# Attention with two layer norms: blocks of four steps, whole second products, smaller gathers and a new layout of the side work

## The diff under test

The tensor and scalar engines go over the steps in blocks of four. In a block the scores and shifted scores are interleaved one by one, and the second product is computed whole (512 columns) twice per block, where it was a half after every step. The transposed maxima move from the ring of the scores to the banks of the exponentials. Query, key, value, mixing and output products stand at the heads of blocks. The gathers fetch 48 rows for each half where they fetched 64: the row of ones is written once into the slots. The order of DMA issues, rope steps, reciprocals and sums over the steps is new. At the end, one tile of the normalised heads is computed by the vector engine.

```diff
-LEAD = 16
-PV_LAG = 4
-FIRST, LAST = -22, STAGES * STEPS + 9 * STEPS
+LEAD = 16
+BLOCK = 4
+FIRST, LAST = -28, STAGES * STEPS + 9 * STEPS
+ROPE_AT = [6, 7, 8, 11, 12, 13, 15, 16, 17, 19, 20, 21, 22, 23]
...
-    return prepared_at(at, -8, 4, -15)      # query
+    return prepared_at(at, -8, 4, -16)
...
-    return prepared_at(at, -7, 2, -13)      # key
+    return prepared_at(at, -7, 0, -12)
...
-    return prepared_at(at, -7, 6, -11)      # value
+    return prepared_at(at, -7, 4, -8)
...
-    return stage_at(at, -1, 3)              # transposed maxima
+    return stage_at(at, -1, 4)
...
-    b = batch_at(at, 7, 2 + 4 * half)       # output product
+    b = batch_at(at, 7 + half, 4 - 4 * half)
...
                     for h in range(2):
-                        sp.dma_start(qk_slot[HALF * h:HALF * h + HALF, m % SLOTS, side, :, :],
+                        sp.dma_start(qk_slot[HALF * h:HALF * h + TERM_ROWS, m % SLOTS, side, :, :],
...
-            for par in range(2):
-                for side, const in ((0, zeros), (1, ones)):
-                    sp.dma_start(qk_scr[par, side, 6:8]...
+            for h in range(2):
+                sp.dma_start(qk_slot[HALF * h + MAX_ROW:HALF * h + QK_ROWS, :, 1, :, :]..., ones...)
...
-                if (m := stage_at(at, 1, 5)) ...        # store of o_sum
+                if (m := stage_at(at, 1, 4)) ...
-                if (b := batch_at(at, 5, 0)) ...        # load of den, att
+                if (b := batch_at(at, 4, 6)) ...
-                if (b := batch_at(at, 5, 5)) ...        # store of den_rcp
+                if (b := batch_at(at, 5, 1)) ...
-                if (b := batch_at(at, 5, 7)) ...        # load of den_rcp
+                if (b := batch_at(at, 5, 4)) ...
-                if (m := stage_at(at, -1, 4)) ...       # rows of the maxima
+                if (m := stage_at(at, -1, 5)) ...
-                if (m := stage_at(at, 0, -22)) ...      # gather
+                if (m := stage_at(at, -4, 7)) ...
...
                 for j in range(GH):
-                    mm = pe.matmul(o_ps[32 * j:32 * j + 32, cols], v_slot[:, m % V_SLOTS, c, j, :],
-                                   probs[:, c, j // 2, j % 2, cols], ...)
+                    mm = pe.matmul(o_ps[32 * j:32 * j + 32, :], v_slot[:, m % V_SLOTS, c, j, :], probs[:, c, j // 2, j % 2, :], ...)
...
-                bank = ring_bank("maxima")
+                bank = t_bank("maxima")
...
-                    scores(ahead, 0)
-                    shifted_scores(now, 1)
-                    shifted_scores(now, 0)
-                    scores(ahead, 1)
-                    weighted_values(*divmod(chunk, TILES), half)
+                late = (at - BLOCK) // PAIRS
+                shifted(at, 1)
+                score(at, 0)
+                shifted(at, 0)
+                score(at, 1)
+                score(at + 1, 0)
+                shifted(at + 1, 1)
+                weighted_values(late)
+                score(at + 1, 1)
+                shifted(at + 1, 0)
+                shifted(at + 2, 1)
+                score(at + 2, 0)
+                score(at + 2, 1)
+                shifted(at + 2, 0)
+                weighted_values(late + 1)
+                shifted(at + 3, 1)
+                score(at + 3, 0)
+                score(at + 3, 1)
+                shifted(at + 3, 0)
...
-                if (b := batch_at(at, 5, 3)) ...        # reciprocal of the denominators, on DVE
+                if (b := batch_at(at, 4, 7)) ...
-                    if (b := batch_at(at, 7 + half, 6 - 4 * half)) ...   # sums, on DVE
+                    if (b := batch_at(at, 8, 4 * half)) ...
...
-                if (m := stage_at(at, -1, 1)) is not None:
+                if (m := stage_at(at, -1, 2)) is not None:
                     split_maxima(m)
```

More of the change, by code:

```diff
@@ L95, in first_dens_at, with uses_before, shifted_uses @@
 def first_dens_at(at):
-    return at == (STAGES - 2) * STEPS + 6
+    return at == (STAGES - 1) * STEPS
 def out_at(at, half):
-    b = batch_at(at, 7, 2 + 4 * half)
+    b = batch_at(at, 7 + half, 4 - 4 * half)
     return b if b != BATCH - 1 else None
+def uses_before(kinds):
+    before, count = [], {}
+    for kind in kinds:
+        before.append(count.get(kind, 0))
+        count[kind] = count.get(kind, 0) + 1
+    return before
 def ring_uses():
-    kinds, before, count = [], [], {}
-    for at in range(FIRST, LAST):
-        here = []
+    kinds = []
+    for at in range(FIRST, LAST, BLOCK):
         if query_at(at) is not None or key_at(at) is not None:
-            here.append("qk")
+            kinds.append("qk")
         if value_at(at) is not None:
-            here.append("value")
-        if maxima_at(at) is not None:
[L115 to L128, removed]
+            kinds.append("value")
+        if mixed_at(at) is not None:
+            kinds.append("mixed")
+        if first_dens_at(at):
+            kinds.append("dens")
+        if out_at(at, 0) is not None or out_at(at, 1) is not None:
+            kinds.append("out")
+        for step in range(at, at + BLOCK):
+            if score_step(step) is not None:
+                kinds += ["score", "score"]
+    return kinds
+def shifted_uses():
+    kinds = []
+    for at in range(FIRST, LAST, BLOCK):
+        if maxima_at(at) is not None:
+            kinds.append("maxima")
+        for step in range(at, at + BLOCK):
+            if shifted_step(step) is not None:
+                kinds += ["shifted", "shifted"]
+    return kinds
 def rope_table():
@@ L288, in body @@
         last_att_ready = sem("last_att_ready")
+        last_tile_ready = sem("last_tile_ready")
         last_z_full = sem("last_z_full")
@@ L360, in _ @@
             for at in range(FIRST, LAST):
-                if (b := prepared_at(at, -7, 4, -11)) is not None:
+                if (b := batch_at(at, 5, 1)) is not None and b < BATCH - 1:
+                    sp.wait_ge(rcp_ready, b + 1)
+                    if b:
+                        sp.wait_ge(att_in_done, b * 32)
+                    sp.dma_start(rcp_scr.rearrange("q (e f) -> (q e) f", f=BATCH_DENS), den_rcp[:, :]) \
+                        .then_inc(rcp_out_done, 16)
+                if (b := prepared_at(at, -4, 1, 6)) is not None:
+                    sp.wait_ge(rope, rope_count(b, 1, ROPE_STEPS))
+                    if b >= 2:
+                        sp.wait_ge(s_full, (b - 1) * GROUPS * 2 * STEPS)
+                    for side in range(2):
+                        spread(b, side)
+                if (b := prepared_at(at, -7, 2, -11)) is not None:
                     sp.wait_ge(qk_read, b * 2)
@@ L368, in _ @@
                             .then_inc(swap_done[b % 2], 16)
-                if (m := stage_at(at, -1, 4)) is not None:
+                if (m := stage_at(at, 1, 4)) is not None and m % 2 == 1 and m < STAGES - GROUPS:
+                    j, b = m // 2, m // GROUPS
+                    sp.wait_ge(o_read, j + 1)
+                    if j % 2 == 0 and b >= 2:
+                        sp.wait_ge(den_in_done, (b - 1) * 16)
+                        sp.wait_ge(att_in_done, (b - 1) * 32)
+                    sp.dma_start(o_scr[b & 1, j % 2].rearrange("j a r c -> (j a r) c"), o_sum[:, j % 2, :]) \
+                        .then_inc(o_out_done[j % 2], 16)
+                if (b := batch_at(at, 5, 4)) is not None and b < BATCH - 1:
+                    sp.wait_ge(rcp_out_done, (b + 1) * 16)
+                    sp.dma_start(att[:, 1, :], rcp_scr.unsqueeze(0).to_broadcast([HD, HEADS, SEQ])) \
+                        .then_inc(att_in_done, 16)
+                if (m := stage_at(at, -1, 5)) is not None:
                     sp.wait_ge(maxima_read, m + 1)
@@ L377, in _ @@
                         ).then_inc(mrow_done[m % 2], 16)
[L379 to L391, removed]
+                if (b := batch_at(at, 4, 6)) is not None and b < BATCH - 1:
                     for n in range(2):
@@ L400, in _ @@
                         .then_inc(att_in_done, 16)
[L402 to L421, removed]
+                if (b := batch_at(at, 9, 6)) is not None and b < BATCH - 1:
                     sp.wait_ge(norm, (b + 1) * NORM_STEPS)
@@ L424, in _ @@
                         .then_inc(y_out_done[b % 2], 16)
+                if (m := stage_at(at, -4, 7)) is not None:
+                    gather(m)
                 if (b := batch_at(at, -10, 7, 2)) is not None and b > 4:
@@ L445, in _ @@
             uses = iter(range(len(RING_KINDS)))
-            t_uses = iter(range(STAGES * STEPS * 2))
-            read = {"score": s_read, "qk": qk_read, "value": v_read, "maxima": maxima_read, "mixed": mixed_read, "dens": last_rcp_ready,
+            t_uses = iter(range(len(T_KINDS)))
+            read = {"score": s_read, "qk": qk_read, "value": v_read, "mixed": mixed_read, "dens": last_rcp_ready,
                     "out": z_read}
@@ L456, in ring_bank, with t_bank @@
                 return n % RING
+            def t_bank(kind):
+                n = next(t_uses)
```

(110 more changed lines are left out.)

49 lines of the change are left out of this document (23 added, 26 removed).

## The program it belongs to

```python
# x: (16, 512, 128) f32; wq, wk, wv, wo, weight: (128, 128); 16 heads of 8
xq, xk = rope(x @ wq.T), rope(x @ wk.T)
xv = x @ wv.T
probs = softmax(einsum('bqhd,bkhd->bhqk', xq, xk) / sqrt(8))
att = einsum('bhqk,bkhd->bqhd', probs, xv).reshape(B, S, 128) @ wo.T
x = layernorm(x + att)
y = layernorm(x + x @ sign(weight).T)
```

## The kernel as it stood

| | |
|---|---|
| time, median of 3 runs | 754.66 us (754.56 to 755.8) |
| the profiled execution's own time | 753.77 us |
| its span | 752.0 us |
| tensor engine busy | 720.5 us (96%) |
| vector engine busy | 667.0 us (89%) |
| scalar engine busy | 621.7 us (83%) |
| pool engine busy | 403.6 us (54%) |
| chain of waits | PE 68%, DVE 23%, DMA 4% |
| gathers of queries and keys | 256 issues of 128 KB, 3.6 us to landing |

### One profiled run, no edit

One profiled execution on the slowest core, in us unless ns is written; L12 is line 12 of the kernel. 1 busy time (PEld: TensorE's weight loads), 2 busy tenths in 40 slices (PEclk: granted clock), 3 DMA queues, 4 the chain that ended last, 5 costly groups with the idle time before them and its releaser, 6 DMA issues.

```text
span 752.0 us, 18487 instructions
## 1 busy us (share of the span) xinstructions
PE 720.5 (96%) x6600; PEld 228.5 (30%) x6600; DVE 667.0 (89%) x1120; ACT 621.7 (83%) x1219; POOL 403.6 (54%) x690
## 2 busy tenths in 40 slices
PE   3789999999999999999999999999999999999996
PEld 1223233233333323333333333333323333323234
DVE  4589998999999899999989999998999999899944
ACT  0138988989888898988988898898898989898993
POOL 4174528384654838465473946547393654723324
PEclk9559999999999999999999999999999999999999
DMA  6633443644544453554545455454435545433201
GB/s 215 165 102 98 147 121 101 166 113 144 147 140 127 133 158 101 160 143 129 138 138 143 100 166 141 137 132 145 130 100 184 132 129 131 140 112 79 63 18 29
DMA packets 78555, 95.85 MB, mean 127 GB/s; under 512 B 15360, under 2 KB 50176, under 8 KB 78464
## 3 DMA queue, kind: packets, MB, share of 16 engines
q1 hardware_dynamic: 78464, 94.67, 44.4%
HBM read 47.22 MB, written 38.76 MB: 114 GB/s over the span
## 4 chain that ended last, share of the span: by engine, by line
PE 68%; DVE 23%; DMA 4%; issue 2%; POOL 1%; SPq 1%; ACT 0%; POOLq 0%; DVEq 0%
PE o_ps L491 26%; DVE neg_max L733 21%; PE r_ps L476 17%; PE t_ps L467 10%; PE r_ps L502 5%; PE r_ps L544 4%; PE r_ps L520 2%; PE r_ps L507 2%; DMA att<-rcp_scr 1%; DVE sums L758 1%; DMA rcp_scr<-den_rcp 1%; PE r_ps L514 1%; DMA qk_swap<-qk_raw 1%; DMA qk_slot<-qk_scr 0%; DVE last_rcp L764 0%
## 5 line engine op out<-in xcount | busy, mean ns | idle before, releaser
L733 DVE TENSOR_REDUCE neg_max<-r_ps 128x1 f32<-128x512 f32 x1024 | 625.8, 681 | 57.4 <-PE r_ps L476 56.9
L639 ACT ACTIVATE probs<-t_ps 128x512 f32<-128x512 f32 x1024 | 549.5, 597 | 16.0 <-PE t_ps L467 7.9
L476 PE MATMUL r_ps<-qk_slot 48*128 48x512 bf16 x1024 | 321.2, 391 | 14.5 <-DMA qk_slot<-qk_scr 12.5
L491 PE MATMUL o_ps<-probs,v_slot 128*32 128x256 f32 x4096 | 326.5, 391 | 0.8 <-issue 0.8
L467 PE MATMUL t_ps<-qk_slot 51*128 51x512 bf16 x1024 | 307.0, 383 | 0.0
L476 PEld LDWEIGHTS r_ps<-qk_slot 48*128 48x128 bf16 x1024 | 72.9, 94 | 240.3 <-DVE neg_max L733 107.7
L491 PEld LDWEIGHTS o_ps<-probs,v_slot 128*32 128x32 f32 x4096 | 81.1, 108 | 182.8 <-issue 142.7
L821 POOL TENSOR_TENSOR rope_b<-qk_swap,cos_sin 128x512 f32<-128x512 f32 x30 | 38.1, 1270 | 78.6 <-DMA qk_swap<-qk_raw 78.6
L840 POOL CAST max_parts<-neg_max 128x16 bf16<-128x16 f32 x64 | 12.7, 198 | 120.3 <-DVE neg_max L733 120.3
L467 PEld LDWEIGHTS t_ps<-qk_slot 51*128 51x128 bf16 x1024 | 63.0, 94 | 10.6 <-ACT probs L639 4.2
L899 POOL TENSOR_TENSOR sq<-z 128x512 f32<-128x512 f32 x30 | 31.2, 1040 | 49.6 <-ACT z L674 49.6
(11 more groups left out here) (92 smaller groups left out, 406.1 us busy)
## 6 DMA issues: line engine op xcount, KB each, us to landing
qk_slot<-qk_scr SPq DMA_DIRECT2D x256, 128.0 KB, 3.6
qk_scr<-parts SPq DMA_DIRECT2D x32, 384.0 KB, 3.0
qk_scr<-parts SPq DMA_DIRECT2D x32, 256.0 KB, 3.2
qk_swap<-qk_raw SPq DMA_DIRECT2D x30, 256.0 KB, 3.5
o_scr<-o_sum SPq DMA_DIRECT2D x30, 256.0 KB, 2.0
x_all<-x_t SPq DMA_DIRECT2D x16, 256.0 KB, 3.1
qk_scr<-parts SPq DMA_DIRECT2D x32, 128.0 KB, 3.1
att<-o_scr SPq DMA_DIRECT2D x15, 256.0 KB
```

Of the source, the lines that this page charges most:

```text
L476: pe.matmul(r_ps[:, ring_bank("score"), :], qk_slot[rows, m % SLOTS, 0, u, P * c:P * c + P], qk_slot[rows, m % SLOTS, 1, u, :], start=True ...
L491: mm = pe.matmul(o_ps[32 * j:32 * j + 32, cols], v_slot[:, m % V_SLOTS, c, j, :], probs[:, c, j // 2, j % 2, cols], start=(c == 0 and m % ...
L639: act.activation(probs[:, c, u, h, :], t_ps[:, n % T_BANKS, :], ACT.Exp, scale=SCALE).then_inc(p_ready, 1)
L733: dve.tensor_reduce(neg_max[:, m % 3, h, u, c:c + 1], r_ps[:, next(score_banks), :], AX.X, ALU.max, negate=True).then_inc(s_read, 1)
```

## Measured

The edit saved 4.8% of the run time.

The changed kernel takes 719.0 us (718.37 to 719.79, 4 runs); the kernel before takes 755.23 us beside it. The ratio is 0.952, with a 95% interval of 0.951 to 0.953: 36 us less, faster than the lower end of the forecast range (729 us).

A forecast was written before the change was run, and what follows sets the result against it. The tensor engine was taken as the limit; of some 50 us saved there, the vector engine's idle time allowed 47 at most. A third, 15 us, plus perhaps 1 us at the start, gave 739 us, range 729 to 752.

The forecast's parts named there:

- The tensor engine sets the pace: Steady state before the change: tensor engine busy 118.7 of 120 us, vector engine 111.5; one step costs the former 1.11 us.
- About 0.11 us is paid at each turn: Steady steps: a half second product takes 0.57 us alone, 0.46 us in a row; the score side probably pays as much.
- halving the turns saves about 50 us of tensor work: Steady loop: whole second products every two steps save about 0.10 us per step, some 50 us over 512 steps.
- The vector engine's idle time, 8.5 of 120 us or about 47 us in all: Over some 660 us of steady work, the vector engine's idle share limits the gain to 47 us at the very most.
- a third of it, 15 us: Steady loop: expected gain, as extra products at block heads, four banks and two nearly equally loaded engines keep some idle time.
- The start gains 1 us: Start of the kernel: reduced gather, dropped constant rows and fewer rope operations before the first row maxima, worth perhaps 1 us.
- The strongest way to the other side: Reciprocal four steps earlier: vector engine waits 1 us in each of 15 batches; with item 6, 757 us; slower 0.13.
- The three banks of the exponentials cut the longer runs of score products: Steady loop: together with the reciprocal's waits this eats the gain and makes 757 us; no separate size given.

## Looking back

### Why the direction was right and the size was not

**The main cause.** The kernel gained 36 us because the tensor engine turns from score products to the second product half as often: with the second product cut in two halves that stand apart and all else as changed, 27.5 us come back (746.5 against 719.0 us), while two halves that follow each other cost 1.7 us (720.7 us). Fewer turns mean less work for the tensor engine, which had been the limit, and the vector engine behind it stands still less: 3.0 us where it was 8.5 us in 120 us of the steady part. In these runs the gain came only with the layout around it. The same whole products in the old layout made the kernel 46 us slower (801.2 us), and the other products moved straight behind a second product cost the changed kernel 54.6 us (773.6 us).

**Point by point.**

1. *The tensor engine sets the pace and the vector engine is close behind.* Right. With the second product in halves that stand apart it is busy for 120.0 of 120 us; once its work is reduced, the vector engine is the limit, with 117.0 of 120 us.
2. *About 0.11 us is paid at each turn, on both sides, and halving the turns saves about 50 us of tensor work.* The mechanism is right, and the trace after shows both sides: a whole second product takes 1.00 us where two halves took 1.14, and three pairs of score products take 0.79 us, 0.10 us more than three times the 0.23 us from pair to pair. The Trainium skill, TensorEngine Tiling (Array Packing), section Key Properties, says that "Changing tiling mode (not just tile) drains the TensorE". By that rule the cost hangs on turns and not on the number of instructions, and the runs agree: 720.7 us with twice the instructions, 746.5 us with twice the turns. Here the turns are between score products that use half of the rows and second products in tiles of 32 columns. The two also differ in their type, bf16 and fp32, and no run tells the part of the tiling from that of the type.
3. *The vector engine's idle time, 8.5 of 120 us or about 47 us in all, is the most that can be had, and a third of it, 15 us, will come, which makes 739 us.* This is the step that failed: the bound held and the share was mis-sized. The idle time fell to 3.0 of 120 us, so two thirds of the room came. The time for one batch fell from 43.50 to 41.30 us, and the stretch from the first to the last score reduction by 34 us, against the 15 us of the forecast. The third was no row's number. It was justified by extra products at the heads of blocks and by two engines taking turns to wait. The extra products (those for queries, keys, values, mixing and output, six in a batch) are just what the layout disarms. Two pairs of score products stand between a second product and an extra one, so no stretch of the steady part without a score product is longer than 1.34 us. An extra product takes one of the four banks itself; the other three, at 0.61 us for each reduction, hold up to 1.8 us of work (an estimate). That nearly covers such a stretch: after, the vector engine waits for scores 8 times in 120 us, for 0.3 us at the most, and 16 reductions follow each other without a gap (9.65 us). Where an extra product follows a second one directly, 2.05 us pass without a score product, and the vector engine stands still for about 1 us. This count was missing in the forecast: the longest stretch on the tensor engine without a score product, against the work that lies in the banks.
4. *The start gains 1 us by the smaller gathers and fewer rope operations.* Right for the first reduction, which is 1.2 us earlier, and too small for the fill as a whole: the first exponential is 2.7 us earlier (48.3 to 45.6 us). Gathers of 64 rows with their constant rows put back cost 3.6 us, and with them the first of the 15 reciprocals of the denominators starts 3.5 us later.
5. *The strongest way to the other side: the earlier reciprocal waits 1 us for two transfers in each batch.* It did not happen. None of the 15 reciprocals has any idle time of the vector engine before it.
6. *The three banks of the exponentials cut the longer runs of score products.* They do: a run of five pairs takes 1.88 us, where five times 0.23 us and a turn would make about 1.25. It costs nothing, since the vector engine is busy meanwhile.

**What the layout is worth beside the turns.** The changed kernel with the turns put back is still 9 us below the kernel before. The smaller gathers are worth 3.6 us, and the maxima in the banks of the exponentials 12.9 us, both measured with few turns; what they are worth with many was not tried.

**A reason that fell on the way.** When whole products in the old layout had taken 801 us, it seemed that the cause was four shifted score products in a run, where the scalar engine has only three banks for them. Runs of three and five in the old layout (772.0 us) and runs of four in the new one (808.0 us) both moved the time the way this would, but two steps with such a wait take 2.39 us, as fast as the vector engine works anyway. In both the moved second products also came nearer to or farther from other products. That the other products' place is enough by itself is shown by moving them alone (773.6 us); how much of that loss goes through the scalar engine, which waits for the same products in order to copy them, is not separated. Runs of four with the other products kept clear of the second products were not tried, so the evenness is cleared by the trace alone, and only for stretches without other products.

### What to carry to other kernels

Between products of different tilings of the tensor engine (here of different types too), count the turns: merging halves was worth it here though it changed neither the columns nor the flops. Before merging, count the longest stretch in which that engine feeds neither of its readers; it must stay below the work that lies in their banks, without the bank that the long product takes itself. So keep long products apart with a few score products between them, or the same merge loses more than it gains. And when a limit moves to the next engine, size the gain by whether that engine will have gaps in its supply, not by a round share of its idle time.

### What the runs showed of the hardware

- A turn between the two kinds of products costs the tensor engine about 0.1 us each way at a granted clock of 1.00: in the kernel before a half second product takes 0.57 us alone and 0.46 us in a row of five (40 matmuls in 2.29 us), and two pairs of score products, which start 0.23 us apart, take 0.54 us.
- Twice as many matmuls of half the width, in the same tiling and in a row, take the same 1.00 us on the tensor engine; the kernel took 1.7 us more in 719.
- Two products of about 1 us each, in a row, empty a ring of four banks of 512 columns, of which the second product takes one: its reader, at 0.61 us for each bank, stood still for 0.8 to 1.1 us behind them where it had only reductions to do, and for 0.2 to 0.6 us where it had other work in between.
